# A two-layer interaction network on one core: startup transfers on two queues, layer one's sums taken from SBUF

### What does this kernel compute?

```python
e = jnp.stack([tbl_0[ids[:, 0]], ..., tbl_31[ids[:, 31]]], axis=1)   # (1024, 32, 64)

def _cin_layer(h, h0, W, b):
    Wr = W.reshape(W.shape[0], h.shape[1], h0.shape[1])
    x = jnp.einsum('bhd,bmd,ohm->bod', h, h0, Wr) + b[None, :, None]
    return jax.nn.relu(x)
x1 = _cin_layer(e, e, W1, b1)                # 128 outputs
direct2 = _cin_layer(x1[:, :64], e, W2, b2)  # 128 outputs
z = jnp.sum(jnp.concatenate([x1[:, 64:], direct2], axis=1), axis=-1)
h = jnp.concatenate([z, dense_ctx], axis=1)  # (1024, 208)
h = jnp.maximum(h @ W_top1 + b_top1, 0.0)
h = jnp.maximum(h @ W_top2 + b_top2, 0.0)
y = h @ W_top3
```

### What does the change do?

Six things are changed.

- The four stores of the first gathered rows are issued on two queues, two on SyncE's and two on ScalarE's, with a semaphore for each pair.
- The load of the shared rows (`apart`) is issued behind the loads of `rot` for chunk 0.
- `x_turned` of chunk 0 is issued on ScalarE's queue, while SyncE issues `x_arr`.
- The low part of the leftover product of chunk 1 is computed by VectorE (`low16`), not by an adding transfer; from chunk 2 on the transfer does it as before.
- The order of the first instructions is changed on VectorE and ScalarE; the sums of chunk 0 are taken inside the first phase.
- For all chunks layer one's sums are taken of `x1` in SBUF, with a plain copy into a scratch tile of 8 slots and a wait after the eighth, and no longer of PSUM with a second ReLU. TensorE's first product of the next chunk then waits for `x1` and not for the sums.

```diff
+        again1 = sb("again1", [P, EX // 2, D])
...
+        def spread_turned(queue, s):
+            for r in range(2):
+                for u in range(2):
+                    queue.dma_start(x1_arr[1][s][64 * r:64 * r + 64, u, :],
+                                    repeated(u, 16 * (1 - r), 16)).then_inc(x1_arr_here[s][1], 16)
...
-            for qp in range(2):
-                for again in range(2):
-                    store(sp, 0, qp, again, stored0)
-            sp.wait_ge(stored0, 16 * STORES)
+            for again in range(2):
+                store(sp, 0, 0, again, stored0[0])
+            sp.wait_ge(stored0[0], 8 * STORES)
             load_fields(0, 0)
-            load_apart(0, 0)
             for t in range(4):
                 load_rot(0, 0, t)
+            load_apart(0, 0)
+            sp.wait_ge(stored0[1], 8 * STORES)
...
-            for order in range(2):
-                spread_x1(0, 0, order)
+            spread_x1(0, 0, 0)
...
+            def low16(i, k):
+                dve.wait_ge(z5h_ready, 2 * i + k + 1)
+                dve.tensor_tensor(z5_parts[64:128, :], z5, z5_parts[0:64, :].bitcast(F32),
+                                  op=ALU.subtract).then_inc(z5_low_first, 1)
...
-            def sum1_begin(i, k):
+            def sum1(i, k):
                 act.wait_ge(x1_ready, 2 * i + k + 1)
                 if exists(i, k, 1):
                     act.wait_ge(kept1, 2 * i + k)
-                relu_sums(ps1, b1_sb, sums1, slice(0, P), 0, EX // 2)
-            def sum1_end(i, k):
-                relu_sums(ps1, b1_sb, sums1, slice(0, P), EX // 2, EX).then_inc(sum1_done, 1)
+                for e in range(EX):
+                    last = act.activation(again1[:, e % (EX // 2), :], x1[:, e * D:(e + 1) * D], ACT.Copy,
+                                          accum_out=sums1[:, e:e + 1])
+                    if e == EX // 2 - 1:
+                        last.then_inc(sum1_begun, 1)
+                        act.wait_ge(sum1_begun, 2 * i + k + 1)
+                last.then_inc(sum1_done, 1)
                 act.wait_ge(sum1_done, 2 * i + k + 1)
                 act.activation(feat_b[:, bass.ds((2 * i + k) * EX, EX)], sums1[:], ACT.Copy).then_inc(kept1, 1)
...
+            for again in range(2):
+                store(act, 0, 1, again, stored0[1])
             high16(0, 0)
             relu1(0, 0)
+            act.wait_ge(x1_ready, 1)
+            spread_turned(act, 0)
+            high16(0, 1)
...
                 if j == 0 and exists(i, k, 1):
-                    pe.wait_ge(sum1_done, 2 * i + k)
+                    pe.wait_ge(x1_ready, 2 * i + k)
```

More of the change, by code:

```diff
@@ L152, in build @@
         rows_here = [sem(f"rows_here{part}") for part in range(2)]
-        stored0, stored = sem("stored0"), sem("stored")
+        stored0, stored = [sem(f"stored0_{qp}") for qp in range(2)], sem("stored")
         fields_here, apart_here = sem("fields_here"), sem("apart_here")
@@ L165, in build @@
         x1_arr_here = [[sem(f"x1_arr_here{s}_{cp}") for cp in range(2)] for s in range(2)]
-        sum1_done, sum2_done = sem("sum1_done"), sem("sum2_done")
+        sum1_begun, sum1_done, sum2_done = sem("sum1_begun"), sem("sum1_done"), sem("sum2_done")
         kept1, kept2 = sem("kept1"), sem("kept2")
@@ L228, in spread_x1 @@
                         sp.wait_ge(z2_ready, PAIRS2 * (2 * i + k))
[L229 to L232, removed]
+                    spread_turned(sp, s)
             for part in range(2):
                 sp.wait_ge(rows_here[part], 8 * JG)
-            for qp in range(2):
-                for again in range(2):
-                    store(sp, 0, qp, again, stored0)
-            sp.wait_ge(stored0, 16 * STORES)
+            for again in range(2):
+                store(sp, 0, 0, again, stored0[0])
+            sp.wait_ge(stored0[0], 8 * STORES)
             load_fields(0, 0)
-            load_apart(0, 0)
             for t in range(4):
                 load_rot(0, 0, t)
+            load_apart(0, 0)
+            sp.wait_ge(stored0[1], 8 * STORES)
             sp.wait_ge(fields_here, 16)
@@ L326, in add_leftover @@
             def add_leftover(i, k):
-                pool.wait_ge(z5_minus_ready, 2 * i + k)
+                pool.wait_ge(z5_minus_ready, 2 * i + k - 1)
                 gate(i, 3 * (k % 2))
@@ L356, in _ @@
             pool.wait_ge(row_ready, 4)
-            pool.wait_ge(stored0, 16 * STORES)
+            for qp in range(2):
+                pool.wait_ge(stored0[qp], 8 * STORES)
             gathers(0)
@@ L362, in group @@
             def group(i):
-                add_leftover(i, 1)
+                if exists(i, 1, 2):
+                    add_leftover(i, 1)
                 pool.wait_ge(stored, 16 * STORES * (i + 1))
@@ L432, in products16 @@
                 dve.wait_ge(apart_here, 16 * (2 * i + k + 1))
-                if exists(i, k, 2):
-                    dve.wait_ge(z5_low_here, 16 * (2 * i + k - 1))
+                if exists(i, k, 3):
+                    dve.wait_ge(z5_low_here, 16 * (2 * i + k - 2))
                 elif exists(i, k, 1):
-                    dve.wait_ge(z5_low_first, 1)
+                    dve.wait_ge(z5_low_first, 2 * i + k)
                 if exists(i, k, 1):
@@ L508, in phase @@
                     products16(i, k + 1)
+                if not exists(i, k, 1):
+                    low16(i, k + 1)
                 if exists(i, k, 1):
@@ L522, in phase @@
                 products2(i, k, 7, last)
-            products16(0, 0)
             products1(0, 0, 0)
             products1(0, 0, 1)
-            dve.wait_ge(z5h_ready, 1)
-            dve.tensor_tensor(z5_parts[64:128, :], z5, z5_parts[0:64, :].bitcast(F32),
-                              op=ALU.subtract).then_inc(z5_low_first, 1)
+            products16(0, 0)
+            low16(0, 0)
             phase(0, 0)
@@ L549, in high16 @@
                     act.wait_ge(mm1_done, 3 if isinstance(i, int) and 2 * i + k == 1 else 3 * (2 * i + k - 1) + 2)
+                if exists(i, k, 2):
                     act.activation(z5_parts[64:128, :], z5, ACT.Copy, scale=-1.0).then_inc(z5_minus_ready, 1)
@@ L556, in relu1 @@
                 if exists(i, k, 1):
+                    act.wait_ge(sum1_done, 2 * i + k)
                     for cp in range(2):
@@ L586, in sum2 @@
                 act.wait_ge(mm2_done, PAIRS2 * (2 * i + k + 1))
-                rows = slice(0, P)
-                relu_sums(ps2[k % 2], b2_sb, sums2, rows).then_inc(sum2_done, 1)
+                ps = ps2[k % 2]
+                for e in range(EX):
+                    half, at = divmod(e * D, HALF)
+                    last = act.activation(ps[:, half, at:at + D], ps[:, half, at:at + D], ACT.Relu, bias=b2_sb[:],
+                                          accum_out=sums2[:, e:e + 1])
+                last.then_inc(sum2_done, 1)
                 act.wait_ge(sum2_done, 2 * i + k + 1)
@@ L614, in phase @@
             def phase(i, k, last=False):
-                if not last:
+                if not last and exists(i, k, 1):
                     high16(i, k + 1)
@@ L621, in phase @@
                     sum2(i, k - 1)
+                else:
+                    sum1(i, k)
                 high(i, k, 3)
@@ L627, in phase @@
                     relu1(i, k + 1)
-                    sum1_begin(i, k + 1)
-                    sum1_end(i, k + 1)
+                    sum1(i, k + 1)
                 high(i, k, 7)
+            for part in range(2):
+                act.wait_ge(rows_here[part], 8 * JG)
+            for again in range(2):
+                store(act, 0, 1, again, stored0[1])
             high16(0, 0)
             relu1(0, 0)
+            act.wait_ge(x1_ready, 1)
+            spread_turned(act, 0)
+            high16(0, 1)
             act.wait_ge(dense_here, 48)
-            sum1_begin(0, 0)
-            sum1_end(0, 0)
             phase(0, 0)
@@ L681, in apart16 @@
                 pe.wait_ge(z5h_ready, 2 * i + k + 1)
-                if exists(i, k, 1):
-                    pe.wait_ge(z5_low_here, 16 * (2 * i + k))
+                if exists(i, k, 2):
+                    pe.wait_ge(z5_low_here, 16 * (2 * i + k - 1))
                 else:
-                    pe.wait_ge(z5_low_first, 1)
+                    pe.wait_ge(z5_low_first, 2 * i + k + 1)
                 for half in range(2):
@@ L754, in _ @@
             pe.wait_ge(w2m_ready, 1)
-            pe.wait_ge(stored0, 16 * STORES)
+            pe.wait_ge(stored0[0], 8 * STORES)
             keep_awake(8)
```

### Where does the old version spend its time?

How to read it: one execution, slowest core, us unless ns; L and a number is a source line. 1 busy time by engine, 2 the same in 40 slices (tenths; PEclk the granted TensorE clock), 3 DMA queues, 4 the chain that set the end, 5 groups by cost and what they waited for, 6 DMA issues and landing times.

```text
span 2077.4 us, 27439 instructions
## 1 busy us (share of the span) xinstructions
PE 2039.6 (98%) x6876; PEld 1297.6 (62%) x6876; DVE 1985.8 (96%) x915; ACT 1698.3 (82%) x4942; POOL 1424.2 (69%) x832
## 2 busy tenths in 40 slices
PE   4999999999999999999999999999999999999999
PEld 2566666666666666666666666666666666666664
DVE  3999999999999999999999999999999999999992
ACT  2788888888888888888888888888888888888883
POOL 5677677777777777777777777767777777776431
PEclk9999999999999999999999999999999999999999
DMA  6787788788788787788788788787788788788750
GB/s 215 197 219 219 203 218 220 196 222 219 202 221 216 198 218 220 204 222 213 202 219 218 205 219 213 202 219 215 208 216 216 205 217 215 211 216 215 199 139 0
DMA packets 124048, 426.66 MB, mean 205 GB/s; under 512 B 25553, under 2 KB 25937, under 8 KB 115714
## 3 DMA queue, kind: packets, MB, share of 16 engines
q1 hardware_dynamic: 92562, 322.24, 52.9%
q0 software_dynamic: 31472, 104.25, 25.1%
HBM read 195.97 MB, written 12.60 MB: 100 GB/s over the span
## 4 chain that ended last, share of the span: by engine, by line
DVE 39%; issue 20%; PE 16%; DMA 13%; ACT 5%; SPq 4%; DVEq 2%; POOL 1%; ACTq 0%; POOLq 0%
DVE z L502 27%; PE ps L696 11%; DMA rot<-field_rows 11%; DVE z_low L463 6%; DVE z L454 4%; SPq L231 4%; PE ps L674 3%; ACT z_high L598 3%; DVE leftover L439 2%; ACT ps L566 1%; DMA z_parts<-leftover 1%; PE ps L787 1%; DMA fields<-field_rows 0%; DMA x_turned<-x 0%; POOL gathered L309 0%
## 5 line engine op out<-in xcount | busy, mean ns | idle before, releaser
L344 POOL TENSOR_TENSOR z_low<-z,z_high 128x2048 fp32r<-128x2048 f32 x128 | 593.8, 4639 | 265.9 <-ACT z_high L598 243.1
L598 ACT ACTIVATE z_high<-z 128x2048 fp32r<-128x2048 f32 x320 | 612.4, 1914 | 168.0 <-DVE z L502 167.9
L566 ACT ACTIVATE ps<-ps,b_sb 128x64 f32<-128x64 f32 x2048 | 599.8, 322 | 12.9 <-PE ps L696 8.3
L309 POOL DMA_INDIRECT gathered<-in_table,row_no x256 | 515.8, 2015 | 71.7 <-issue 65.2
L566 ACT ACTIVATION_READ_ACCUMULATOR ps<-ps,b_sb 128x1 f32 x2048 | 496.2, 242 | 0.0
L463 DVE TENSOR_TENSOR z_low<-z,z_high 128x2048 fp32r<-128x2048 f32 x192 | 468.9, 2442 | 14.5 <-ACT z_high L598 11.1
L674 PE MATMUL ps<-z,w_sb 128*128 128x512 f32 x1024 | 462.5, 595 | 5.9 <-ACT ps L566 4.4
L696 PE MATMUL ps<-z,w_sb 128*128 128x512 f32 x1024 | 462.0, 594 | 0.9 <-DVE z L502 0.9
L696 PE MATMUL ps<-z_high,w_high 128*128 128x512 f32 x1280 | 428.5, 456 | 0.0
L696 PE MATMUL ps<-z_low,w_high 128*128 128x512 f32 x1280 | 352.9, 397 | 2.6 <-POOL z_low L344 2.6
L696 PE MATMUL ps<-z_high,w_low 128*128 128x512 f32 x1280 | 350.8, 395 | 0.0
(11 more groups left out here) (58 smaller groups left out, 1323.4 us busy)
## 6 DMA issues: line engine op xcount, KB each, us to landing
rot<-field_rows SPq DMA_DIRECT2D x256, 512.0 KB, 6.7
x_arr<-x SPq DMA_DIRECT2D x128, 512.0 KB, 3.5
x_turned<-x SPq DMA_DIRECT2D x256, 256.0 KB, 4.4
zs<-z POOLq DMA_DIRECT2D x64, 1024.0 KB, 10.8
fields<-field_rows SPq DMA_DIRECT2D x63, 512.0 KB, 5.3
leftover<-field_rows SPq DMA_DIRECT2D x64, 256.0 KB, 7.0
z_parts<-leftover POOLq DMA_DIRECT2D x63, 256.0 KB, 6.7
field_rows<-gathered POOLq DMA_DIRECT2D x62, 128.0 KB, 4.0
```

Of the source, the lines that this page charges most:

```text
L309: pool.indirect_dma_start(gathered[:, j * D:(j + 1) * D], None, table, bass.IndirectOffsetOnAxis(ap=row_no[:, part, n:n + 1], axis=0)).the ...
L344: pool.tensor_tensor(z2_low[:, LOW_SLOT[p], :, :], z[:, SLOT2[p], :, :], z2_high[:, HIGH_SLOT[p], :, :].bitcast(F32), op=ALU.subtract).the ...
L566: last = act.activation(ps[rows, half, at:at + D], ps[rows, half, at:at + D], ACT.Relu, bias=bias[rows, :], accum_out=sums[rows, e:e + 1])
L598: act.activation(z2_high[:, HIGH_SLOT[p], :, :], z[:, SLOT2[p], :, :], ACT.Copy).then_inc(high_ready, 1)
```

### How long did it take before?

| | |
|---|---|
| time, median of 3 runs | 2078.6 us (2073.53 to 2079.23) |
| the profiled execution | 2079.09 us, its span 2077.4 us |
| PE (TensorE) busy | 2039.6 us, 98% |
| DVE (VectorE) busy | 1985.8 us, 96% |
| ACT (ScalarE) busy | 1698.3 us, 82% |
| POOL (GpSimd) busy | 1424.2 us, 69% |
| 0 to 20 us | PE 0.00, DVE 5.31 us busy, DMA share 0.45 |
| 40 to 60 us | PE 12.75, DVE 10.61 us busy, granted clock 0.76, DMA share 0.89 |
| 60 to 80 us | PE 20.00, DVE 19.94 us busy, granted clock 0.99 |
| 1000 to 1062 us (two chunks) | PE 62.00, DVE 61.65, ACT 52.67 us busy, granted clock 1.00 |

### What was expected?

The prediction took transfers to bound the startup, then TensorE and an equally long VectorE and ScalarE round without slack. Its sum was 2078.6 - 2.5 + 15.5 - 1.4 = 2090.2, say 2089 us, range 2071 to 2100 us.

### What happened to the run time?

The kernel needs nearly the same time, 0.3% less.

The changed kernel takes 2070.6 us (median of 10 runs, 2068.28 to 2072.71) where the kernel before takes 2075.96 us in runs beside them (median of 10, 2073.53 to 2079.23): 5.4 us less, a ratio of 0.997 with a 95% interval of 0.9961 to 0.998. The forecast of 2089 us was on the wrong side, and its range of 2071 to 2100 us just misses the time.

The account below looks back on a forecast made before the run.

Parts of the forecast that it names:

- No slack in the round of VectorE and ScalarE: In the loop, VectorE's z_low is released by ScalarE's z_high behind layer one's sums, so any lengthening there counts every chunk.
- The wait costs 0.25 us: In each chunk's layer-one sums, the new wait after the eighth drains ScalarE, costing net some 0.25 us.
- Reading x1 instead of PSUM I take as even: In layer one's sums, changing the source from PSUM to x1 in SBUF was taken to neither gain nor cost time.
- the 15.5 us: Loop cost of the new wait after the eighth sum: 62 chunks x 0.25 us, added to the time.
- the way to the other side: SBUF copies at least 0.02 us faster each, startup gains 5 us or more: 2072 us; faster by over 0.3% had chance 0.2.
- TensorE's round was nearly as long as the other one: In the loop, VectorE's and ScalarE's round was claimed as long as TensorE's, which was busy 62.00 of 62.00 us.
- a reserve that is used up once: In the loop, TensorE stands 1.4 us behind VectorE's product, absorbing 1.4 us of added time once.
- the sum started from 2078.6 us: Time of the kernel before, 2078.6 us, to which the prediction's terms were added.
- The startup gives 2.5 us: Before about 57 us, earlier stores, rot and x_turned were to save 2.5 us, no more because transfers were already busy.
- shared transfer engines: In the startup, transfers already used 0.89 of the engines' time at 40 to 60 us; x_turned lands earlier, x_arr later.

### Why was the prediction wrong?

**What made the kernel faster.** The main cause is the part of the change that concerns layer one's sums in the loop: they are taken of x1 in SBUF, with the waits that go with this. With this part alone on the kernel before, the time was 2068.54 us beside 2075.03 us (ratio 0.9974, 0.9962 to 0.9986), all that the whole change gives (0.997). With all the rest of the change and the old sums it was 2073.25 us (ratio 0.9993, 0.9982 to 1.0004). A sum over 64 columns of x1 in SBUF follows the one before after 0.24 us, one over PSUM with ReLU and bias after 0.29 us. Sixteen of them, with the new wait, shorten ScalarE's way from x1 to z_high from 6.31 to 5.50 us in each chunk. VectorE's z_low and TensorE's leftover products hang on what comes behind it. They waited before (VectorE 5.0 us in 27 places; TensorE's weight loads 7.5 us and its matmuls 1.2 us for the adding transfer of the leftover) and hardly do now (no wait of VectorE for z_high, 0.2 us of TensorE for that transfer). The stretch from x1 of chunk 1 to x1 of chunk 63 fell from 1927.77 to 1923.69 us.

How much of these 4.1 us the shorter sums themselves give is not settled. Before, the distance from one x1 to the next alternated between 31.09 and 31.02 us (medians). In the changed kernel it is 31.01 us, and it is 31.01 us, too, with the rest of the change and the old sums, where ScalarE's way still takes 6.26 us. These two kernels share one more wait of ScalarE, for its last sum, ahead of x1. With it, a register instruction of ScalarE no longer stands between x1 and the first sum, which in every other chunk started 1.21 us after x1 and now starts 1.13 us after it. That is some 2.7 us in 62 chunks (an estimate from the medians), and it needs no shorter sum. The kernel with this part alone has the wait as well. The rest of the loop's gain lies in single longer distances, in some of which TensorE waits for the leftover's adding transfer. No run has the added wait alone.

**No slack in the round of VectorE and ScalarE: right.** The prediction held that a longer way of ScalarE would come through to the end in each chunk. That holds. With only a wait after the eighth sum put into the kernel before, that way grew by 0.12 us and the loop by 0.10 us a chunk, 6.25 us in all; the time rose to 2082.7 us (ratio 1.0035).

**The wait costs 0.25 us: twice what it measured.** The measured growth was 0.12 us. The prediction read the price at the end of the sums, where the last accumulator read has grown to 0.29 us and a different instruction follows; behind the eighth sum the read takes 0.24 us, the next sum starts 0.17 us later than it would, and the sums behind it then run closer.

**"Reading x1 instead of PSUM I take as even": the step that failed.** It is worth 16 x 0.05 = 0.8 us a chunk, with the queue at the end of the sums 0.93 us (6.43 us with the wait and PSUM, 5.50 with the wait and x1), several times the wait, and with the other sign. So the 15.5 us that the prediction added for 62 chunks were not there: the wait with the old sums cost 6.25 us in the loop, and with sums of x1 the loop took 4.1 us less than before. The prediction had named this as the way to the other side, at 2072 us: it asked for 0.02 us a sum, which came more than twice over, and for 5 us of the startup, which did not come. That this figure lies near the measured 2070.6 us is luck in part. No row of before had a short sum read from SBUF; the rows of long instructions, which it could be judged by, are dominated by their columns. The Trainium skill, Perfetto Trace Analysis, Optimizing Scalar/DVE Operations, gives ScalarE an overhead of about 93 ns on SBUF and 51 ns on PSUM. By that the new form should have been slower; 0.24 against 0.29 us from sum to sum goes the other way, and the measurement decides.

**Why 0.8 us a chunk gives only 0.07.** TensorE's round was nearly as long as the other one, as the prediction had said. In the changed kernel x1 of four chunks in a row came at 968.74, 999.76, 1030.77 and 1061.78 us, 31.01 us apart, with TensorE busy 62.00 of 62.00 us between 1000 and 1062 us. A shorter round of ScalarE and VectorE can only take away what stands above it: the loop's 62 chunks took 1927.77 us, 5.1 us above 62 x 31.01 us, and 1923.69 us after, 1.1 us above. So the same part that costs its full length when it grows gives almost nothing once it is shorter. With the new wait moved to a sum that had long ended (5.36 instead of 5.50 us) the loop stayed at 1923.65 us. In that run x1 came every 30.93 to 30.95 us for five chunks behind a single delay, while TensorE took no less than 31.01 us for any: the 31.01 us are TensorE's own.

**The other two terms.** TensorE stood 1.4 us behind VectorE's product, and the prediction took these as a reserve that is used up once. With the wait alone this distance did not end at nothing: it ran down by 0.1 to 0.2 us a chunk and jumped up again where TensorE waited for the leftover's adding transfer, between 0.6 and 2.0 us over the whole loop. And the sum started from 2078.6 us, the median of three runs; over ten runs the kernel before took 2075.96 us, so that 2.6 us of the miss come from there.

**The startup gives 2.5 us: about right in size, incomplete in its parts.** Between the two profiles it is 2.3 us, up to x1 of chunk 1. VectorE's third product, which had waited 2.58 us for x_turned, starts at 52.87 instead of 55.10 us. TensorE comes earlier by the same amount only with its clock: the 8 instructions that started at 57.45 us start 0.7 us earlier, and they took 5.24 us before, with a granted clock of 0.50 from 58 to 60 us, and 3.60 us after. The x_arr products did not come earlier, for two reasons. The first is the one that the prediction gave, shared transfer engines: with x_turned beside it the second x_arr transfer took 6.2 us and landed at 47.2 us, and with x_turned behind it 4.2 us, landing at 44.6 us. The second it did not have: issuing x_turned holds ScalarE for 5.57 us, VectorE's work on the leftover waits 4.58 us for ScalarE, and so the x_arr products start at 48.46 us, 1.2 us after x_arr had landed. With x_turned issued by SyncE behind x_arr and the rest of the change kept, they started at 44.67 us, x1 of chunk 1 came at 66.35 instead of 69.02 us, and the time was 2068.1 us beside 2075.03 (ratio 0.996, 0.9949 to 0.9971). The Trainium skill, DMA: Bandwidth & Descriptors, Issuing engines are not separate DMA queues, says that issuing from several engines at once saves only the time of issuing. The trace agrees: the second queue saved SyncE's 4.7 us and took 5.57 us from an engine that was needed. How much the startup part is worth in the mean is not settled: three executions of the old startup code took 31.53, 31.96 and 27.40 us from x1 of chunk 0 to x1 of chunk 1, and in them the stores of the next rows went out at 41.62, 41.19 and 38.08 us. In all five traces of the changed startup they went out by 37.69 us; that this is always so is not shown.

**What the medians do not have.** The profiled spans differ by 9.9 us, the medians by 5.4 us. In the tail, a granted clock of 0.83 from 2020 to 2040 us cost the profiled execution of before 2.8 us; the changed kernel's had 1.00. This is one execution's clock and not shown to be the change. From 1990 us to the end the clock was below 1.00 in all three profiles with the old sums (0.96 before, 0.98 with the wait alone and with the old sums in the changed kernel), and 1.00 in four of the five with sums of x1; but in the fifth, with x_turned on SyncE's queue, it was 0.98. There is one profile of each kernel, so neither a link nor chance is shown.

### What carries over to other kernels?

When several rounds of engines are nearly equally long, the price of a change has two slopes: what lengthens the longest of them counts in full (0.10 of 0.12 us a chunk came through), what shortens it counts only down to the next round (0.07 of 0.8 us). So find both rounds before sizing a term, and don't call an instruction's new operands even where no row has them: with 16 of them in each chunk, 0.05 us each was several times the price of the wait. And look between the instructions: a wait that seems to cost nothing can move a register instruction off the path. A transfer moved to a second queue is issued by an engine that may be the next one needed; look at what that engine does behind the issue.

### What was unexpected of the hardware?

- A 64-column instruction of ScalarE with an accumulator read follows another after 0.24 us when it reads SBUF and after 0.29 us when it reads PSUM (with a bias). Copy or ReLU makes no difference (241 and 243 ns). Writing to PSUM shortens the instruction itself to 210 ns, but not the distance of 0.24 us.
- A wait of ScalarE for its own sum costs 0.12 to 0.14 us net between two sums; moved to a sum that has long ended it takes that back (5.36 against 5.50 us from x1 to z_high).
- A register instruction of ScalarE's queue takes 0.04 us; between x1 and the first sum it delays the sum by 0.08 us (1.21 against 1.13 us).
- The issue of four transfers of 256 KB, as the profile lists them, takes 5.57 us on ScalarE's queue and 4.72 us on SyncE's in the busy startup, where the same four take 3.1 us in the loop.
- The last gathers' issue varies from 0.94 to 3.06 us between executions of the same code, and moves the next stores by 3.5 us.
